# An attention and feed-forward kernel: a new order of the attention steps, copies of transposed probabilities shared two and two, and a rearranged head

### What is the reference?

```python
x = rotate(x, theta, phi)                       # four components, pairs turned by an angle
emb = silu(sin_emb(timestep)) @ W_ada + b_ada   # (512,) @ (512, 1024)
scale, shift = split(emb)
x = ln(x) * (1 + scale) + shift                 # 512 tokens x 512
q, k, v = x @ Wq + bq, x @ Wk + bk, x @ Wv + bv # 16 heads of 32
scores = q @ k.T / sqrt(32) + attention_bias    # per head 512 x 512
probs = softmax(where(mask, -inf, scores))
x = x + (probs @ v) @ Wo + bo
h = ln(x) * g2 + beta2
x = x + gelu2(h @ W1 + b1) @ W2 + b2            # hidden size 2048
x = adapter_with_expert(x, domain_id)           # 512 -> 128 -> 128 -> 512, then a layer norm
x = relu(x + finite_differences(x) * dt)        # gradients along both axes
```

### What was edited?

- TensorE, per step: scores, transposes of heads 0 and 1, then context and spread of step s-2, then the jobs and the transposes of heads 2 and 3. Before, context and spread stood ahead of the first transpose. Each projection is now one job of twelve products instead of two of six in different places.
- VectorE, per step: the four bias-and-maximum operations follow each other; behind the last come the reciprocals, the copies of transposed heads 1 and 3, and then the context of step s-2. ScalarE copies head 0 behind the first exponential and head 2 behind the last, and the spread reciprocals behind the second.
- Head: the first parts of Wq and Wk are loaded by the sync queue behind x. W_ada is multiplied by the silu column and summed in pairs of tiles on ScalarE and VectorE, so that TensorE has 16 products with a column of ones instead of 32 (64 and 32 matmul instructions), and they stand behind the transposes of x. The rows of scale and shift are made ahead of the first step, in the banks of the transposed probabilities, instead of as two jobs in steps 3 and 4. The numbers of warming matmuls change.

```diff
-JOB_QK = {1: 6, 2: 10, 3: 13}
-JOB_ROWS = (8, 9)
-JOB_OA = ((12, 15, 16, 17), (18, 19, 20, 21))
-JOB_O, JOB_H = range(22, 26), range(26, 30)
+JOB_QK = {1: 6, 2: 8, 3: 11}
+JOB_OA = ((10, 13, 14, 15), (16, 17, 18, 19))
+JOB_O, JOB_H = range(20, 24), range(24, 28)
 OUTPUT_GROUPS = [range(GROUPS // 2), range(GROUPS // 2, GROUPS - 1), range(GROUPS - 1, GROUPS)]
 EARLY_STAGES = len(OUTPUT_GROUPS) - 1
 
 
-V_AT = ((0, 0),), ((0, 1),), ((1, 0), (1, 1)), ((1, 2), (1, 3))
+V_AT = ((0, 1),), ((0, 2),), ((1, 1),), ((1, 2),)
 V_TAKEN = ((0, 3), (1, -1), (1, 3), (2, -1))
 WEIGHTS_ROUNDED_AT, Q_SPLIT_AT = ((1, 0), (1, 2)), (1, 3)
-QK_AT = {1: (((2, 0), (2, 1)), ((2, 3), (3, 0))), 2: (((5, 0), (5, 1)), ((6, 0), (6, 2))), 3: (((8, 0), (8, 1)), ((9, 0), (9, 1)))}
-QK_ROUNDED = {1: ((2, 2), (3, 1)), 2: ((5, 2), (6, 3)), 3: ((8, 2), (9, 2))}
-QK_TAKEN = {1: ((2, 3), (3, 2)), 2: ((5, 3), (7, -1)), 3: ((8, 3), (9, 3))}
-ROWS_AT, ROWS_TAKEN = ((3, 3), (4, 1)), ((4, 0), (4, 2))
-OA_AT = (((7, 1), (10, 0), (10, 3), (11, 1)), ((12, 0), (12, 3), (13, 2), (14, 1)))
-OA_TAKEN = (((7, 3), (10, 2), (11, 0), (11, 3)), ((12, 2), (13, 1), (13, 3), (14, 3)))
+QK_AT = {1: ((2, 1), (3, 1)), 2: ((5, 1), (6, 1)), 3: ((8, 1), (9, 1))}
+QK_TAKEN = {g: tuple((s, 3) for s, _ in QK_AT[g]) for g in QK_AT}
+OA_AT = (((7, 1), (10, 1), (11, 1), (12, 1)), ((12, 3), (13, 1), (14, 1), (14, 3)))
+OA_TAKEN = (((7, 3), (10, 3), (11, 3), (12, 3)), ((13, -1), (13, 3), (14, 3), (15, -1)))
 O_FIRST_AT = (STEPS - 1, 1)
 W1_ROUND_AT = (((5, 0), (6, -1), (6, 0), (6, 2)), ((9, 0), (9, 2), (10, 0), (10, 2)),
-               ((11, 1), (11, 3), (12, 0), (12, 2)), ((13, 0), (13, 2), (14, 0), (14, 2)))
-
-W1_SPLIT_AT = {0: (9, 10), 1: ((9, 1), (10, -1), (10, 1), (10, 3)), 2: ((11, 2), (12, -1), (12, 1), (12, 3))}
+               ((11, 1), (11, 2), (12, 0), (12, 2)), ((13, 0), (13, 2), (14, 0), (14, 2)))
+
+W1_SPLIT_AT = {0: (9, 10), 1: ((9, 1), (10, -1), (10, 1), (11, -1)), 2: ((12, -1), (12, 1), (12, 2), (13, -1))}
 
 MASKS_FROM, POOL_HEADS = 2, (0, 1)
-BO_AT = 5
+BO_AT = 2
...
-WARM_UP = (24, 2, 2, 6, 2, 2)
+WARM_UP = (46, 0, 4, 8, 4, 0)
...
+                for which, (out, name) in enumerate(((raw_q, "wq"), (raw_k, "wk"))):
+                    sp.dma_start(out[:, 0, :], a[name][:, 0, :]).then_inc(first_in[which], 16)
...
+                for i in range(2):
+                    k = HX * i + 1
+                    dve.wait_ge(ada_in[k], 16)
+                    dve.wait_ge(ada_scaled, i + 1)
+                    v.scalar_tensor_tensor(ada_sums[:, i, :], w_ada[:, k, :], silu[:, k:k + 1], ada_sums[:, i, :], ALU.mult,
+                                           ALU.add).then_inc(ada_summed, 1)
+                dve.wait_ge(first_rounded, 1)
+                v.scalar_tensor_tensor(wq[1][:, 0, :], raw_q[:, 0, :], DH ** -0.5, wq[0][:, 0, :].bitcast(F32),
+                                       ALU.mult, ALU.subtract).then_inc(first_split_q, 1)
...
                     for i in range(GH):
                         bias_and_max(s, i)
-                        if i == 1 and s:
-                            take_turned(s - 1, 1)
-                        if i == 2 and s:
-                            invert(s - 1)
                         if i == GH - 1:
+                            if s:
+                                invert(s - 1)
                             spoil(s)
-                            if s >= 2:
-                                take_ctx(s - 2)
+                            if s:
+                                take_turned(s - 1, 1)
+                                take_turned(s - 1, 3)
                         others(s, i)
+                    if s >= 2:
+                        take_ctx(s - 2)
                 invert(STEPS - 1)
                 take_turned(STEPS - 1, 1)
...
                 for t in range(T):
+                    if t in (0, HX):
+                        act.wait_ge(waved, 3)
+                        act.wait_ge(ada_in[t], 16)
+                        nc.scalar.activation(ada_sums[:, t // HX, :], w_ada[:, t, :], ACT.Identity, scale=silu[:, t:t + 1]).then_inc(ada_scaled, 1)
                     if t == HX:
                         convert_mask(0)
-                        convert_mask(1)
...
                         exponent(s, i)
-                        if s and i < GH - 1:
-                            take_turned(s - 1, (0, 2, 3)[i])
-                        if i == GH - 1 and s >= 2:
+                        if s and i == 0:
+                            take_turned(s - 1, 0)
+                        if i == 1 and s >= 2:
                             copy_recip(s - 2)
-                        if s == 0 and i in (1, 3):
-                            convert_mask(2 + i // 2)
+                        if s == 0 and i:
+                            convert_mask(i)
                         for which, (w, source, scale) in enumerate(((wq, raw_q, DH ** -0.5), (wk, raw_k, 1.0))):
                             if (s, i) == WEIGHTS_ROUNDED_AT[which]:
                                 act.wait_ge(rest_in[which], 16)
                                 nc.scalar.activation(w[0][:, 1:, :], source[:, 1:, :], ACT.Identity, scale=scale).then_inc(rest_rounded, 1)
                         for g in range(1, GROUPS):
                             for which, round_it in enumerate((round_q, round_k)):
-                                if QK_ROUNDED[g][which] == (s, i):
+                                if QK_TAKEN[g][which] == (s, i):
                                     round_it(g)
-                        for n in range(2):
-                            if ROWS_TAKEN[n] == (s, i):
-                                copy_row(n)
+                        if s == 0 and i < 2:
+                            copy_row(i)
+                    if s:
+                        take_turned(s - 1, 2)
...
                 def cond_row(n):
-                    bank_free(JOB_ROWS[n])
                     for k in range(DT):
-                        last = nc.tensor.matmul(job_bank(JOB_ROWS[n])[:, k * P:(k + 1) * P], cond[:, n, k:k + 1].to_broadcast([P, P]),
+                        last = nc.tensor.matmul(ps_p[n][:, k * P:(k + 1) * P], cond[:, n, k:k + 1].to_broadcast([P, P]),
                                                 ident[:, :], start=(k == 0), stop=(k == DT - 1))
-                    last.then_inc(job_filled, 1)
+                    last.then_inc(rows_filled, 1)
...
                     if u >= 2:
                         pe.wait_ge(turned_taken[u % 2], u // 2)
+                    else:
+                        pe.wait_ge(rows_copied, u + 1)
...
-                            places = QK_AT[g][which]
-                            for k, place in enumerate(places):
-                                if place == (s, i):
-                                    share = 3 * DT // len(places)
-                                    project(which, g, k * share, (k + 1) * share)
-                    for n in range(2):
-                        if ROWS_AT[n] == (s, i):
-                            cond_row(n)
+                            if QK_AT[g][which] == (s, i):
+                                project(which, g)
...
-                pe.wait_ge(waved, 3)
-                for k in range(DT):
-                    pe.wait_ge(ada_in[k], 16)
-                    for m in range(2 * DT):
-                        last = nc.tensor.matmul(ps_cond[:, m:m + 1], w_ada[:, k, m * P:(m + 1) * P], silu[:, k:k + 1],
-                                                start=(k == 0 and m == 0), stop=(k == DT - 1 and m == 2 * DT - 1))
-                last.then_inc(cond_summed, 1)
...
+                pe.wait_ge(shared.ident_made, 5)
+                for i in range(2):
+                    pe.wait_ge(ada_summed, i + 1)
+                    for m in range(2 * DT):
+                        last = nc.tensor.matmul(ps_cond[:, m:m + 1], ada_sums[:, i, m * P:(m + 1) * P], ones[:, :],
+                                                start=(i == 0 and m == 0), stop=(i == 1 and m == 2 * DT - 1))
+                last.then_inc(cond_summed, 1)
...
+                for n in range(2):
+                    cond_row(n)
                 for s in range(STEPS):
                     scores(s)
-                    if s >= 2:
-                        context(s - 2)
-                        spread(s - 2)
                     for i in range(GH):
                         if s:
                             turn(s - 1, i)
-                        jobs(s, i)
+                        if i == 1 and s >= 2:
+                            context(s - 2)
+                            spread(s - 2)
+                        if i:
+                            jobs(s, i)
```

More of the change, by code:

```diff
@@ L229, in attention @@
         step_x, silu = sb("step_x", [P, 2]), sb("silu", [P, DT])
-        minus, shifted_mean = sb("minus", [P, 1]), sb("shifted_mean", [P, T])
+        minus, ones, shifted_mean = sb("minus", [P, 1]), sb("ones", [P, 1]), sb("shifted_mean", [P, T])
```

(28 more changed lines are left out.)

### What does the profiler show before the change?

One profiled execution on the slowest core, in us unless ns is written; L12 is line 12 of the kernel. 1 busy time (PEld: TensorE's weight loads), 2 busy tenths in 40 slices (PEclk: granted clock), 3 DMA queues, 4 the chain that ended last, 5 costly groups with the idle time before them and its releaser, 6 DMA issues. The chain is left out here.

```text
span 327.9 us, 5483 instructions; the slowest of 8 cores (320.6 to 327.9 us)
## 1 busy us (share of the span) xinstructions
PE 282.7 (86%) x2062; PEld 214.0 (65%) x2062; DVE 207.5 (63%) x461; ACT 153.7 (47%) x304; POOL 98.3 (30%) x108
## 2 busy tenths in 40 slices
PE   8499989939777887779778859999999999899894
PEld 8399657726565655555445538988888887687531
DVE  3350664471657867665777859268878379594784
ACT  2450665462674665644556743366646412312222
POOL 1160120490049995232003103000000001754751
PEclk9755999987999999989799999999999999999999
DMA  7999993560554743318203000088421700000004
GB/s 113 324 289 314 326 340 127 141 244 2 184 202 100 265 154 127 92 42 297 90 9 121 2 0 2 9 263 289 151 71 56 284 6 0 33 2 33 27 7 128
DMA packets 14185, 43.16 MB, mean 132 GB/s; under 512 B 1336, under 2 KB 1860, under 8 KB 11856
## 3 DMA queue, kind: packets, MB, share of 16 engines
q1 hardware_dynamic: 13872, 42.30, 39.4%
q10 hardware_dynamic: 288, 0.52, 1.1%
HBM read 41.75 MB, written 1.05 MB: 130 GB/s over the span
## 5 line engine op out<-in xcount | busy, mean ns | idle before, releaser
L698 ACT ACTIVATE at_probs<-at_probs,at_neg_max 128x512 f32<-128x512 f32 x64 | 46.4, 725 | 43.6 <-DVE at_neg_max L553 43.4
L1038 PE MATMUL shared<-h_hi,weights 128*128 128x512 f32 (+1 forms) x152 | 41.9, 360 | 0.3 <-PEq L327 0.3
L1537 PE MATMUL ff_acc<-weights,ff_act_hi 128*128 128x512 f32 x128 | 42.0, 409 | 0.0
L553 DVE CUSTOM_DVE_ANT_0 at_probs<-shared,at_probs 128x512 f32<-128x512 f32 x48 | 32.2, 684 | 12.7 <-PE shared L867 5.3
L882 PE MATMUL at_ps_p<-padded,at_probs 128*128 128x128 f32 x256 | 36.5, 278 | 2.8 <-ACT at_probs_t L708 1.5
L398 POOL TENSOR_TENSOR at_probs<-at_probs,at_masked_add 128x512 f32<-128x512 f32 x28 | 32.0, 1174 | 21.1 <-DMA at_probs<-in_fside_Bx16xSxS 21.1
L882 PEld LDWEIGHTS at_ps_p<-padded,at_probs 128*128 128x128 f32 x256 | 29.4, 142 | 13.5 <-issue 9.2
L708 ACT COPY at_probs_t<-at_ps_p 128x512 f32<-128x512 f32 x47 | 27.3, 581 | 21.8 <-PE at_ps_p L882 21.5
L828 PE MATMUL at_ps_m<-weights 128*128 128x512 f32 x108 | 31.4, 423 | 4.8 <-DVE at_q_lo L523 4.0
L1038 PEld LDWEIGHTS shared<-h_hi,weights 128*128 128x128 f32 x152 | 27.0, 188 | 5.0 <-issue 0.5
L1537 PEld LDWEIGHTS ff_acc<-weights,ff_act_hi 128*128 128x128 f32 x128 | 23.4, 189 | 6.0 <-issue 1.4
(11 more groups left out here) (252 smaller groups left out, 583.7 us busy)
## 6 DMA issues: line engine op xcount, KB each, us to landing
at_probs<-in_fside_Bx16xSxS SPq DMA_DIRECT2D x16, 1024.0 KB, 6.3
raw<-in_L_cond_W SPq DMA_DIRECT2D x4, 1024.0 KB, 7.5
at_w_ada<-in_L_cond_W_ada SPq DMA_DIRECT2D x4, 512.0 KB, 12.0
at_raw_b<-in_L_cond_W SPq DMA_DIRECT2D x2, 1024.0 KB, 8.8
ff_raw<-in_L_cond_W SPq DMA_DIRECT2D x2, 1024.0 KB, 6.8
at_probs<-in_x SPq DMA_DIRECT2D x2, 512.0 KB, 10.4
at_probs_t<-in_L_cond_Wv SPq DMA_DIRECT2D x1, 1024.0 KB, 17.2
at_rows<-in_attention_rows SPq DMA_DIRECT2D x1, 1024.0 KB, 19.3
```

What stands on the lines that cost most here:

```text
L553: v.tensor_tensor_reduce(tile_of(s, head), ps_s[head][:, :], tile_of(s, head), -1.0, 3.0e38, ALU.add, ALU.min, neg_max[s % 2][:, head:head ...
L698: nc.scalar.activation(tile_of(s, head), tile_of(s, head), ACT.Exp, scale=-1.0, bias=neg_max[s % 2][:, head:head + 1], accum_out=sums[s % ...
L1038: last = nc.tensor.matmul(shared.banks[i % SCORE_BANKS][:, tokens], lhs, rhs, start=(k == 0 and tokens.start == 0), stop=(k == len(pairs) ...
L1537: last = nc.tensor.matmul(acc[n % 2][:, :], lhs, rhs, start=(i == 0 and k == 0), stop=(i == FT - 1 and k == 2))
```

### What were the times without the change?

| what | value |
| --- | --- |
| times of three runs | 332.0, 335.55, 348.11 us (median 335.55) |
| profiled execution, its own time | 329.78 us |
| its span on the slowest core | 327.9 us |
| PE busy | 282.7 us (86%) |
| DVE busy | 207.5 us (63%) |
| ACT busy | 153.7 us (47%) |
| POOL busy | 98.3 us (30%) |
| DVE copies of transposed heads (L563), idle before them | 21.1 us, ended by PE |
| ACT copies of transposed heads (L708), idle before them | 21.8 us, ended mostly by PE |

### What was predicted before the run?

The prediction took the attention steps as a loop of hand-overs between engines with no engine full. From 335 us it took 5 us for the head and 10 us for the steps: 320 us, between 309 and 332 us.

### Did it help?

Change in run time: -5.4%.

The changed kernel takes 315.24 us (median of four runs, 314.5 to 317.66 us). The ratio to the kernel before is 0.9457, with a 95% interval of 0.9334 to 0.958: it is faster. The kernel before took 332.0 to 361.34 us beside it: in some executions of every kernel one die is granted a lower clock and the time is longer (348.11 and 361.34 us here), and the ratios leave these out. The rows of before are from core 0 and those of after from core 1, the slowest of each. The profiled execution of before, 329.78 us, was faster than every other execution of that kernel (330.19 us and more), so the two profiles differ by some 3 us less than the kernels do.

The account below looks back on a forecast made before the run.

Parts of the forecast that it names:

- The waits for the late reciprocal copy should go: Attention steps: VectorE's 15.9 us of waiting for the reciprocals should mostly go, as their copy comes two exponentials earlier.
- The head gives 4 to 5 us: Head: half of the W_ada products go, about 7 us, and transposes leave the path; net gain 4 to 5 us.
- A small step stays at 6.3 to 6.6 us: Attention steps with small jobs: the new chain replaces other copies and waits, so the time stays 6.3 to 6.6 us.
- The chain of copy, transpose and scores behind the last maximum: Each attention step: copy 1, transpose 3, then the next scores follow the last maximum, about 1.5 us per step.
- the strongest way to the other side: Rival: the chain adds 1.5 to 2 us to 15 steps, some 27 us, giving 341 us; slower had 0.09.
- A projection step takes 8.3 us: Six attention steps with projections: bound by TensorE, about 8.3 us each, gaining 1 to 1.5 us each.
- The term for TensorE's other products: Projection step: some 5 us of other TensorE products beside two times 1.62 us of projection.
- The value steps gain 1 to 1.5 us each: Attention steps with value jobs: gain 1 to 1.5 us each, like the six projection steps.
- The rest of the steps gain little: Attention steps other than projection and value steps: little gain, within about 10 us for all steps.
- The feed-forward part stays: Feed-forward part, after attention: its time does not change.
- The sum: Whole kernel: 335 us less 5 us for the head and 10 us for the steps, 320 us.

### Why was the prediction right, and which of its terms were not?

The prediction was 320 us (309 to 332 us), with faster by over 2% at 0.74; the kernel takes 315 us, 5.4% less than before.

**The main cause.** The steps are faster because the context of step s-2 was moved on all three engines together. With those three places alone put back, the kernel took 336.6 us, 22 us more than the changed kernel beside it and more than the kernel before (332.8 us). With the old order of the copies as well it took 332.75 us; the kernel that differs from it only by the context's new place took some 17 us less. So in the changed kernel the place is worth 17 to 22 us, with either order of the copies. That is more than the 10.6 us that the steps and the attention work behind them win over the kernel before: without it, what else was changed makes the loop slower (140.9 us against 136.0 us before). No engine's place does it alone: TensorE's put back singly costs 3.5 us, ScalarE's late copy of the reciprocals and VectorE's context ahead of its copies at most 2 us each, which the runs do not tell from nothing. Together they close a chain: TensorE's context delays transpose 0, ScalarE's exponentials slip behind its copy, the reciprocals' copy behind the fourth exponential slips with them, VectorE stands still for it (17.6 us in 12 waits) and only then makes the copy that the next transpose and the next scores wait for. From the end of the last maximum to the next scores it is then 4.8 us instead of 2.2 us in step 13. Two things stay open. Pairs of the three were not run, so whether two of them are enough, and which, is not known. And part of the 22 us is TensorE at a lower clock, granted while it waits more (0.90 instead of 0.95 between the scores of step 2 and step 15, and 284.4 us busy instead of 275.6 us); the chain alone is seen in a step at the full clock, which takes 7.8 us instead of 6.3 us, but its share of the 22 us was not separated.

**"The waits for the late reciprocal copy should go."** Right, and the strongest point of the forecast: there were 15.9 us of them before and there are none after. That it would be won only with the other two places was not in it.

**"The head gives 4 to 5 us."** Right: the mean of the eight cores is 42.6 us before and 37.7 us after, and the changed kernel with the old head took 322.0 us, about 7 us more. The forecast took half of the 13.8 us of products away. They fell to 3.6 us, since their number is halved and they also run at a granted clock of 1.00 instead of 0.50, behind warming matmuls and the transposes of x. The head gains less than that because they start at 25.9 us instead of 14.2 us.

**"A small step stays at 6.3 to 6.6 us."** Nearly: 5.97, 6.34 and 6.48 us were measured. The chain of copy, transpose and scores behind the last maximum adds 2.1 us to a step, and the maxima, which now start sooner and follow each other, win as much. This also settles the strongest way to the other side, in which that chain adds 27 us net: it is there, and it is paid for.

**"A projection step takes 8.3 us."** Mis-sized: the steps that hold one whole projection and no wait take 7.4 us, and TensorE is busy for all of it, so the mechanism (bound by TensorE) is right. The term for TensorE's other products was 5 us, and is about 4.4 us (7.4 less 3.0 us of projection). The six projection steps win 13.2 us instead of 6 to 9 us. Whether the projection is whole or halved matters less than the forecast had it: with halves in their old places, steps 5, 6, 8 and 9 took 7.4 to 7.7 us as well.

**"The value steps gain 1 to 1.5 us each."** Wrong: steps 0 and 1 take 7.4 and 9.1 us, 7.3 and 9.2 us before.

**"The rest of the steps gain little."** Wrong in sign: steps 10 to 14 took 50.2 us instead of 45.3 us on the slowest cores. Step 10 wins 4.3 us, and steps 11 to 14 lose 9.1 us. VectorE waits 7.5 us in step 11 for the third quarter of W1, whose load stands behind the last bias load; the clock of TensorE is granted at 0.57 for the 4.6 us behind the stall; and in step 14 an output job that the change moved behind the last transposes waits 1.5 us for an addition of VectorE. Part of what the order wins is given back there. What the kernel would take without the wait for W1 was not tried.

**"The feed-forward part stays."** Right, 121.5 us before and after. The attention work behind the scores of step 15 wins 2.3 us, which no term had.

**The sum.** The forecast took 5 us for the head and 10 us for the steps; measured are 4.9 us and 8.3 us, 10.6 us with the work behind the last scores. That the 10 us came out is luck in part, as the projection steps win more than was said, and steps 11 to 14 lose what no term had. The time came out below 320 us because the kernel before was taken at 335 us: beside the later runs it took 332.8 to 333.5 us, and the execution whose profile was read is faster than the rest, so that the stages sum to some 3 us less than the 18 us between the medians.

**Is it the copies, which the change hands to VectorE?** Not in the total. With the old sharing of the copies put back, the ratio to the kernel before was 0.948 (0.9381 to 0.958), against 0.9438 (0.9362 to 0.9513) for the changed kernel; the difference is inside both intervals. But the loop was 10.6 us slower up to step 11 and 7.9 us faster behind it, so a gain of the copies may be hidden by what the later steps give back. **Is it the whole jobs?** In part: with halves in the old places the kernel took 320.0 us, 5.3 us more. In the old order of the steps, with everything else as changed, the loop took 140.9 us against 136.0 us before; whether the whole jobs or the moved output and W1 jobs cost that is not shown.

### What carries over to other kernels?

In a loop of hand-overs between engines, ask of each small operation what stands behind it in its own queue: an operation with a step to spare (here a context two steps old) belongs behind the one that releases the next round, and its inputs must be asked for early enough that it never waits. Move all its parts together and undo them singly and together, as parts that cost at most 4 us alone cost 22 us when they close one chain. Compare stage by stage too: a total that does not move can hide a loss of 10 us and a gain of 8 us. And a loop that gets faster comes sooner to its loads: look at the next transfer that it will meet.

### What did the runs show of the hardware?

A tiny operation of VectorE, the addition on 128x4 elements behind the reciprocals, took 0.16 us while GpSimd did nothing, and 0.91 us when a GpSimd addition was running that ended 0.02 us before it. Both from timelines of the kernel after:

```profile
79.43 1.28 POOL L415 TENSOR_TENSOR x<-x,at_cond_rows 128x512 f32<-128x512 f32 x1
...
79.82 0.91 DVE L586 TENSOR_TENSOR at_recip<-at_recip,at_spoilt 128x4 f32<-128x4 f32 x1
...
149.01 0.16 DVE L586 TENSOR_TENSOR at_recip<-at_recip,at_spoilt 128x4 f32<-128x4 f32 x1
```

The Trainium skill, in "SBUF — State Buffer", section "SBUF: two separate sides", says that GpSimd and a VectorE operation with two SBUF inputs take one pair of ports as an exclusive lock, for the whole instruction; the rows agree. In this kernel that addition stands between the last maximum and the copy that releases the next scores, so the wait is in the loop's chain: the addition takes 0.65 us in step 13 and 0.91 us in step 4, instead of 0.16 us.

TensorE's granted clock was low in the steps around its long waits. In the changed kernel it was 1.00 in steps 3 to 10 and 0.85 and 0.82 in steps 11 and 12, around the wait for W1 (means over the eight cores); with the context's place put back it was 0.80, 0.78, 0.85 and 0.81 in steps 11 to 14. The score products took 0.80 us behind the stall and 0.50 us in steps at the full clock.
